# GpSimd waits at each tile of the dispatch until every row sent so far has landed

## The chip, the cores and the metric

The kernel runs on one core of a Trainium2 chip. The metric is the device time of one execution in microseconds (us), taken as the median of several runs. The engines are named as in the profile: PE is TensorE, PEld its weight loads, DVE is VectorE, ACT is ScalarE, POOL is GpSimd, and SP is SyncE, which here only issues DMAs.

## The reference

The input `x` is 2 x 2048 x 128 in float32, so there are 4096 tokens of 128 features. Two residual blocks follow each other, each with a layer norm of its own.

```python
x = x + attn(layernorm(x))     # a state-space layer (S4D) with a GLU and an output projection
x = x + ffn(layernorm(x))      # a mixture of experts: 14 routed, top 2, and 2 shared

# ffn, per token
gates  = softmax(xf @ router_w)                  # 4096 x 14
top_v, top_i = top_k(gates, 2)
masked = zeros.at[tokens, top_i].set(top_v);  masked /= masked.sum(-1) + 1e-9
expert(e, h) = silu((rmsnorm(h) * rms_w[e]) @ w1[e]) @ w2[e]     # 128 -> 256 -> 128
out    = sum over the two chosen e of masked[e] * expert(e, xf)  +  both shared experts
```

Only the two chosen experts of a token count, so the kernel sorts the 8192 pairs of token and expert by expert, and runs each expert on its own rows.

## The kernel before

The 4096 tokens stand in 32 tiles of 128 (`NT`), and 4 tiles are one chunk (`TILES`), so there are 8 chunks (`CH`). The program is written out by hand for each engine, with semaphores between the engines.

**First part.** The state-space layer is computed for all tokens. It takes the first 102 us and is not touched by the change.

**The chunk loop.** For each chunk PE, ACT and DVE do the GLU, the output projection, the second norm, and the routing. Step by step DVE finds the two experts of each token, counts the rows of each expert, and at L893 has the row numbers `pos` and the two gate weights of the chunk (`pos_ready`). ACT writes the normalised tokens twice, into `hx` (`hx_ready`, L1163): one copy for each of the two experts of a token. A row of `hx` has 130 floats: 128 features, the number of the row in the result, and the gate weight. `hx` and `pos` have a place for every tile, so no engine that fills them waits for the dispatch.

**The dispatch (L579 to L586), which the change touches.** POOL waits for a chunk, and then sends its 4 tiles. A tile takes two indirect DMAs (L584), one for each expert of a token. Each one scatters 128 rows of 130 floats from `hx` to the row numbers in `pos`, into the HBM buffer `xs_dram`, where every expert has a region of its own. That makes 64 indirect DMAs. Each adds 16 to the semaphore `rows_out` when it has landed. Before the change nothing on POOL waits for `rows_out`; the only reader is SP, at L443, which waits for all of it (16 * 2 * 32) ahead of the first block of rows that it loads from `xs_dram`.

**Beside the dispatch.** PE, ACT and DVE run the shared experts for the first 18 of the 32 tiles (L1486, L1505, L1230, L907). When the counts are known, SP (L432) and ACT (L1236) write 14 blocks of padding rows into `xs_dram`, behind the last row of each expert.

**The expert blocks.** The sorted rows are worked on in blocks of 128, 78 of them, in pairs. SP loads a block (L445, `xs_in`), PE turns two of them (L1583), multiplies with the first matrix (L1592) and the second (L1603), ACT copies and applies SiLU between, DVE scales with the gate weights (L980, `yb_ready`) and fetches the weights of the blocks to come (L961), and POOL scatters the result back into token order in `y_dram` (L590), 78 indirect DMAs in all. The remaining 14 tiles of the shared experts are woven into this part (L1564, L1571). PE's instructions are in one fixed order: it turns the first two pairs of blocks, does the first matrix of pair 0, turns pair 2, does the first matrix of pair 1 and the second matrix of pair 0, and so on. Nothing of the shared experts that is woven in here can come ahead of the first pair.

**The end.** When the last written block is in `y_dram`, SP loads it in token order (L463), DVE adds the two rows of each token (L1000, L1001), and SP writes the output (L468).

Of the kernel before, what the change touches and what calls it, by code (L numbers as in the profile page):

```python
# [43 lines left out]
def build_kernel(nc, x, in_w, in_b, log_dt, c_par, log_a, a_imag, d_skip, glu_w, glu_b,  # L44
# [41 lines left out]
    with ctx:  # L86
# [3 lines left out]
        def sem(name):  # L90
            return ctx.enter_context(nc.semaphore(name))
# [238 lines left out]
        rows_out = sem("rows_out")  # L330
# [49 lines left out]
        def _(sp):  # L380
# [47 lines left out]
            for e in range(0, SP_PADS, 4):  # L428
                _, ends = nc.values_load_multi_w_load_instructions(
                    ptab[0:1, e:min(e + 4, SP_PADS)], engines=[mybir.EngineType.SP], min_val=0, max_val=(NULL - 1) * P)  # L430
                for r in ends:
                    sp.dma_start(xs_dram.ap()[bass.ds(r, P), :], xinit[:]).then_inc(pads_out, 16)  # L432
# [5 lines left out]
            def load_rows(n, z0, routed=None):  # L438

                _, places = nc.values_load_multi_w_load_instructions(  # L440
                    btab[0:1, bass.ds(n, 4)], engines=[mybir.EngineType.SP], min_val=0, max_val=NULL)
                if routed is not None:
                    sp.wait_ge(rows_out, routed)  # L443
                for z, r in enumerate(places, z0):
                    sp.dma_start(xs[:, z, :], xs_rows[:, bass.ds(r, 1), :]  # L445
                                 .rearrange("p b c -> p (b c)")).then_inc(xs_in[z], 16)
# [3 lines left out]
            with sp.Fori(0, LOOPS) as it:  # L450
# [4 lines left out]

            sp.wait_ge(ltab_ready, 1)
            _, written = nc.values_load_multi_w_load_instructions(
                ltab[0:1, 0:STEP], engines=[mybir.EngineType.SP], min_val=16 * (ROUTES // P // STEP), max_val=16 * (NBLK // STEP))
            for z, r in enumerate(written):
# [16 lines left out]
        def _(pool):  # L476
# [102 lines left out]
            for c in range(CH):  # L579
                pool.wait_ge(hx_ready, c + 1)  # L580
                pool.wait_ge(pos_ready, c + 1)
                for i in range(TILES * c, TILES * c + TILES):
                    for k in range(2):
                        pool.indirect_dma_start(out=xs_dram.ap(), out_offset=bass.IndirectOffsetOnAxis(ap=pos[:, k, i:i + 1], axis=0),  # L584
                                                in_=hx[:, i, k, :], in_offset=None, bounds_check=NROW - 1,
                                                oob_is_err=False).then_inc(rows_out, 16)  # L586
# [1066 lines left out]
```

## Time and profile before

| what | us |
|---|---|
| median of 3 runs | 346.79 |
| lowest and highest of them | 342.51, 347.44 |
| the profiled execution, its own time | 343.58 |
| span of its instructions, first to last | 341.8 |

The profiled execution is one run of its own. Its span runs from the first to the last instruction, and the 1.8 us between 341.8 and 343.58 lie around that. All times in rows of the trace count from the start of the span. The granted TensorE clock is a share of the full 2.4 GHz, and its mean over the span is 0.905.

### The profile page before, as it was taken

What the parts mean: (1) busy time and instruction counts of PE and PEld (TensorE: products, weight loads), DVE (VectorE), ACT (ScalarE), POOL (GpSimd) and SP (SyncE); (2) the same over time, 40 slices, a digit from 0 to 9 for tenths busy, and PEclk for the clock granted to TensorE, in tenths of its full rate; (3) what the DMA queues carried; (4) which work ended last, traced back from release to release, by engine and by line L of the source; (5) the groups of instructions that cost most, each with busy time, mean ns of one, the idle gap of its engine ahead of it and who ended that gap; (6) DMA issues with size and microseconds to landing.
All of it is one profiled execution on the core that took longest, in us unless ns stands there. A gap on an engine that the chain in (4) does not pass through costs nothing.

```text
span 341.8 us, 9227 instructions
## 1 busy us (share of the span) xinstructions
PE 261.3 (76%) x2810; PEld 239.2 (70%) x2810; DVE 226.5 (66%) x838; ACT 169.2 (49%) x340; POOL 174.1 (51%) x231
## 2 busy tenths in 40 slices
PE   1891765644996667798669699999999999999800
PEld 0891654543874455677558699999999999999800
DVE  6999998899332766767786735154655555555584
ACT  1478355597664864666555722334344434444300
POOL 2689000000370036776777674066777777777720
PEclk9998589996899978969996789999999999999975
DMA  5790056899940001111111163322433334334399
GB/s 136 222 416 25 2 148 184 214 268 297 324 123 0 0 18 48 48 55 41 56 55 50 47 145 73 72 77 73 104 77 98 100 85 111 93 90 108 88 402 304
DMA packets 54576, 41.67 MB, mean 122 GB/s; under 512 B 6247, under 2 KB 50940, under 8 KB 54032
## 3 DMA queue, kind: packets, MB, share of 16 engines
q1 hardware_dynamic: 47552, 31.60, 32.5%
q0 software_dynamic: 4544, 8.47, 7.9%
q10 hardware_dynamic: 2448, 1.20, 1.6%
q8 instruction: 17, 0.28, 0.3%
q14 instruction: 15, 0.12, 0.1%
HBM read 29.14 MB, written 13.02 MB: 123 GB/s over the span
## 4 chain that ended last, share of the span: by engine, by line
PE 53%; DVE 21%; issue 8%; DMA 6%; ACT 4%; DVEq 2%; SPq 2%; POOL 1%; POOLq 0%; ACTq 0%
PE bank L1592 9%; PE bank L1603 9%; PE bank L1505 4%; PE bank L1428 3%; PE bank L1486 3%; PE bank L1571 3%; PE bank L1564 3%; PE bank L1320 2%; PE bank L1382 2%; PE bank L1583 2%; DMA area<-kp_dram 2%; SPq L414 2%; DVE stats L651 2%; DVE x_sb L1001 2%; DVE u L696 2%
## 5 line engine op out<-in xcount | busy, mean ns | idle before, releaser
L590 POOL DMA_INDIRECT y_dram<-area,ybi x78 | 77.2, 990 | 40.4 <-issue 22.0
L584 POOL DMA_INDIRECT xs_dram<-area x64 | 62.7, 980 | 44.7 <-issue 40.3
L961 DVE COPY v<-v 128x512 f32 x84 | 40.1, 477 | 31.1 <-issue 31.0
L1592 PE MATMUL bank<-xn,v 128*128 128x128 f32 x320 | 42.5, 276 | 0.3 <-DVE x_sb L907 0.3
L1603 PE MATMUL bank<-v,xn 128*128 128x128 f32 x312 | 41.2, 275 | 0.0
L1592 PEld LDWEIGHTS bank<-xn,v 128*128 128x128 f32 x320 | 38.9, 192 | 0.6 <-DVE x_sb L907 0.5
L1603 PEld LDWEIGHTS bank<-v,xn 128*128 128x128 f32 x312 | 38.0, 192 | 0.0
L1249 ACT ACTIVATE xn<-bank 128x512 f32<-128x512 f32 x40 | 23.9, 597 | 17.8 <-PE bank L1592 17.5
L1244 ACT COPY xn<-bank 128x256 f32<-128x256 f32 x41 | 15.1, 370 | 26.3 <-PE bank L1583 26.3
L1159 ACT ACTIVATE area<-x_sb,shift,tbuf 128x128 f32<-128x128 f32 x32 | 13.2, 482 | 22.9 <-DVE shift L897 22.8
L1486 PE MATMUL bank<-v 128*128 128x128 f32 x144 | 21.2, 298 | 0.0
L566 POOL TENSOR_TENSOR x_sb<-x_sb,outb_bc 128x1024 f32<-128x1024 f32 x4 | 9.3, 2370 | 21.7 <-PE bank L1382 21.7
L979 DVE COPY ybi<-area 128x2 uint32<-128x2 uint32 x39 | 7.2, 186 | 19.3 <-PE bank L1603 15.9
L1486 PEld LDWEIGHTS bank<-v 128*128 128x128 f32 x144 | 19.4, 211 | 0.0
L1428 PE MATMUL bank<-wT,v 128*128 128x128 f32 x64 | 11.9, 343 | 8.7 <-DVE v L784 8.7
L1373 PE MATMUL bank<-area,u 128*32 128x128 f32 x192 | 9.2, 371 | 10.7 <-DMA area<-kp_dram 10.1
L1428 PEld LDWEIGHTS bank<-wT,v 128*128 128x128 f32 x64 | 10.2, 243 | 9.9 <-DVE v L784 9.9
L554 POOL MEMSET cbig<- 128x128 f32 x1 | 0.2, 204 | 33.1 <-PE bank L1333 33.1
L1222 ACT ACTIVATE area<-bank 128x512 f32<-128x512 f32 x14 | 8.4, 598 | 17.2 <-PE bank L1564 17.2
L980 DVE TENSOR_TENSOR area<-bank,area 128x256 f32<-128x256 f32 x39 | 16.3, 417 | 0.0
L1373 PEld LDWEIGHTS bank<-area,u 128*32 128x32 f32 x192 | 7.6, 151 | 12.2 <-DMA area<-kp_dram 10.8
L1583 PE MATMUL bank<-ident,area 128*128 128x128 f32 x82 | 15.5, 273 | 0.0
(298 smaller groups left out, 636.8 us busy)
## 6 DMA issues: line engine op xcount, KB each, us to landing
area<-kp_dram SPq DMA_DIRECT2D x12, 512.0 KB, 6.9
area<-xs_dram SPq DMA_DIRECT2D x84, 65.0 KB, 1.9
area<-y_dram SPq DMA_DIRECT2D x8, 512.0 KB, 7.0
x_sb<-in_L_attn_x SPq DMA_DIRECT2D x4, 512.0 KB, 7.9
area<-ab_dram SPq DMA_DIRECT2D x2, 1024.0 KB, 6.0
xn<-ab_dram SPq DMA_DIRECT2D x2, 1024.0 KB, 11.1
xn<-kp_dram SPq DMA_DIRECT2D x4, 512.0 KB, 7.3
out_x<-x_sb SPq DMA_DIRECT2D x8, 256.0 KB, 6.2
```

The costliest lines, as they stand in the source:

```text
L584: pool.indirect_dma_start(out=xs_dram.ap(), out_offset=bass.IndirectOffsetOnAxis(ap=pos[:, k, i:i + 1], axis=0), in_=hx[:, i, k, :], in_of ...
L590: pool.indirect_dma_start(out=y_dram.ap(), out_offset=bass.IndirectOffsetOnAxis(ap=ybi[:, z:z + 1].bitcast(U32), axis=0), in_=yb[:, z, :], ...
L961: v.tensor_copy(wc[:, z % STEP], v1_flat.rearrange("p (w m) -> p w m", w=2)[:, :, bass.ds(r, HID)]).then_inc(wc_ready, 1)
L980: v.tensor_tensor(yb[:, z:z + 2], bank[4 + p % 2][:, 0:2 * D].rearrange("p (j d) -> p j d", j=2), xs[:, row:row + 2, D + 1:D + 2].broadcas ...
L1244: a.copy(xsT[:, p % 3], bank[p % 2][:, 0:2 * P]).then_inc(xt_ready, 1)
L1249: a.activation(act_sb[:, p % 3], bank[2 + p % 2][:], ACT.Silu).then_inc(act_ready, 1)
L1373: last = mm(bank[x_ // 4][32 * k:32 * k + 32, P * (x_ % 4):P * (x_ % 4) + P], u[:, h, :], hank[g][:, q, :], start=(x_ % 4 == 0), stop=Fals ...
L1428: last = mm(bank[4][:, P * q:P * q + P], aT[:, c % 2, P * q:P * q + P], wT[:, 3, :], start=True, stop=True)
L1486: last = mm(bank[in_bank(u_)][:, P * e:P * e + P], w1_sb[:, E + e // HC, P * (e % HC):P * (e % HC) + P], h0T[:, P * u_:P * u_ + P], start= ...
L1583: last = tr(bank[p % 2][:, P * j:P * j + P], xs[:, (2 * p + j) % UNROLL, 0:D], ident[:])
L1592: last = mm(bank[2 + p % 2][:, HID * j + P * c:HID * j + P * c + P], wc[:, (2 * p + j) % STEP, 1, P * c:P * c + P], xsT[:, p % 3, P * j:P ...
L1603: last = mm(bank[4 + p % 2][:, D * j:D * j + D], act_sb[:, p % 3, HID * j + P * c:HID * j + P * c + P], wc[:, (2 * p + j) % STEP, 0, P * c ...
```

## The change

In the loop over the tiles POOL gets a wait ahead of the two DMAs of every tile but the first: `rows_out` has to have the count of all the DMAs that were sent before. Tile `i` has `2 * i` DMAs ahead of it, and each adds 16.

```diff
                 for i in range(TILES * c, TILES * c + TILES):
+                    if i:
+                        pool.wait_ge(rows_out, 16 * 2 * i)
                     for k in range(2):
                         pool.indirect_dma_start(out=xs_dram.ap(), out_offset=bass.IndirectOffsetOnAxis(ap=pos[:, k, i:i + 1], axis=0),
                                                 in_=hx[:, i, k, :], in_offset=None, bounds_check=NROW - 1,
```

No instruction moves. Lines behind the place have numbers higher by 2 in the changed kernel (L584 becomes L586, L590 becomes L592). On POOL, at the start of the dispatch, stood before (the names in brackets are the semaphores that an instruction waits for):

```order
L576 MEMSET u 128x14 [waits pool_step]
L584 DMA xs_dram<-area 59264x130 [waits pos_ready,hx_ready,ids_ready]
L584 DMA xs_dram<-area 59264x130 x7
L584 DMA xs_dram<-area 59264x130 [waits pos_ready,hx_ready]
L584 DMA xs_dram<-area 59264x130 x7
```

Now stand there, on the same engine at the same place:

```order
L576 MEMSET u 128x14 [waits pool_step]
L586 DMA xs_dram<-area 59264x130 [waits pos_ready,hx_ready,ids_ready]
L586 DMA xs_dram<-area 59264x130
L586 DMA xs_dram<-area 59264x130 [waits rows_out]
L586 DMA xs_dram<-area 59264x130
```

The eight DMAs of a chunk, which stood behind one wait, are now four pairs, and the wait for `rows_out` stands ahead of each pair but the first of all. At a chunk's first tile it comes on top of the waits for `pos_ready` and `hx_ready`.

## Rows read from the trace of the kernel before

**Rows 1.** The page, part 4: the chain that ended last, by engine.
```profile
PE 53%; DVE 21%; issue 8%; DMA 6%; ACT 4%; DVEq 2%; SPq 2%; POOL 1%; POOLq 0%; ACTq 0%
```
**Rows 2.** POOL's timeline (start us, us, what, idle before and releaser), dispatch to first send.
```profile
124.62 1.23 POOL L584 DMA_INDIRECT xs_dram<-area  x1 [21.96 <-issue]
126.15 0.98 POOL L584 DMA_INDIRECT xs_dram<-area  x1 [0.30 <-issue]
127.43 0.97 POOL L584 DMA_INDIRECT xs_dram<-area  x1 [0.30 <-issue]
...
136.38 0.97 POOL L584 DMA_INDIRECT xs_dram<-area  x1 [1.59 <-DVE area L893]
...
209.18 0.97 POOL L584 DMA_INDIRECT xs_dram<-area  x1 [0.30 <-issue]
222.68 1.24 POOL L590 DMA_INDIRECT y_dram<-area,ybi  x1 [12.52 <-DVE area L980]
```
**Rows 3.** SP's timeline, 190 to 223 us: padding blocks, then the first loads.
```profile
196.91 8.76 SPq L432 DMA_DIRECT2D xs_dram<-xinit  x10
212.00 9.83 SPq L445 DMA_DIRECT2D area<-xs_dram  x12
```
**Rows 4.** PE's timeline, 215 to 222.7 us: shared experts, then the first expert blocks.
```profile
216.95 1.06 PE L1505 MATMUL bank<-v,u 128*128 128x128 f32 x8
217.85 0.60 PE L1583 MATMUL bank<-ident,area 128*128 128x128 f32 x4
218.74 1.13 PE L1592 MATMUL bank<-xn,v 128*128 128x128 f32 x8 [0.29 <-DVE x_sb L907]
219.70 0.38 PE L1583 MATMUL bank<-ident,area 128*128 128x128 f32 x2
219.92 1.06 PE L1592 MATMUL bank<-xn,v 128*128 128x128 f32 x8
220.81 1.06 PE L1603 MATMUL bank<-v,xn 128*128 128x128 f32 x8
```
**Rows 5.** Line L590 by itself: the sends of results, from issue to landing.
```profile
DMA to landing us min/median/max: 2.1/2.3/2.8
```
**Rows 6.** DVE's timeline: the row numbers of a chunk ready, and the first scaled block.
```profile
135.36 0.17 DVE L893 TENSOR_TENSOR area<-area,e 128x4 f32<-128x4 f32 x1
...
221.99 0.42 DVE L980 TENSOR_TENSOR area<-bank,area 128x256 f32<-128x256 f32 x1
```
**Rows 7.** Windows (from:to, length, busy us and instructions by engine, PEclk, DMA share, GB/s).
```profile
124.60:126.60 2.00, 2.00 (x9) 2.00 (x10) 0.47 (x5) 1.97 (x5) 1.68 (x2) 0.50 0.10 33
158.40:190.00 31.60, 25.27 (x160) 21.37 (x160) 24.20 (x153) 18.06 (x43) 23.53 (x24) 0.89 0.16 52
...
197.00:207.00 10.00, 10.00 (x82) 9.60 (x81) 2.97 (x19) 2.96 (x5) 7.56 (x9) 0.92 0.68 145
...
225.00:307.00 82.00, 82.00 (x736) 81.84 (x736) 46.21 (x135) 34.98 (x73) 59.34 (x61) 1.00 0.35 92
```
**Rows 8.** Line L445 by itself: the loads of blocks, from issue to landing.
```profile
DMA to landing us min/median/max: 1.8/1.9/2.0
```
**Rows 9.** PE's timeline, 120 to 127 us: a restart after an idle stretch.
```profile
124.60 2.08 PE L1428 MATMUL bank<-wT,v 128*128 128x128 f32 x8 [2.22 <-DVE v L784]
```
**Rows 10.** The chain that ended last, 318 to 328 us, in order of time.
```profile
320.32 1.96 DMA y_dram<-area,ybi
322.28 3.84 DMA area<-y_dram
```

## The prediction

> **What bounds the kernel now.** I read the chain of waits first. It gives PE about half of the time and POOL 1% [rows 1], and this is misleading for the present question, since POOL is nearly on the path at one place that the shares don't show. So I went to POOL's timeline. The 64 dispatch DMAs start at 124.62 us, the last at 209.18, and most of them stand 1.28 us apart (126.15 to 127.43): a record of 0.97 and a gap of 0.30 [rows 2]. The gap has no releaser; POOL sends as fast as it can. Only at the start of a chunk does it sometimes wait for DVE, as at 136.38, for 1.59. Its mean rate over the 63 steps, (209.18 - 124.62) / 63 = 1.34 us, says that it is limited by its own pace.
>
> Then I asked who waits for the end of the dispatch. SP has its padding blocks issued by 205.67 and loads the first rows at 212.00 [rows 3], 2.82 after the start of the last dispatch DMA and 1.85 after the end of its record. Only the count of landed rows can hold it there. PE is busy with the shared experts until 218.0 and starts the first matrix of pair 0 at 218.74 [rows 4]. From there to 307 PE is busy all the time at the full clock, 82.00 of 82.00 us between 225 and 307 [rows 7], while POOL's results go out beside it. The end hangs on the last of these [rows 10]. So everything after 218.74 is one block of work whose start depends on two things that come close together: PE's shared experts, and the dispatch.
>
> **The change: what is added.** Nothing is removed or moved. 31 waits come in, one ahead of each tile but the first. Behind the waiting instruction stand, on POOL, the rest of the dispatch and then all the sends of results. DVE and ACT don't notice, since `hx` and `pos` have room for all tiles; the chunk loop ends when it did. Those who notice are SP, which waits for all rows, and through it PE.
>
> The period of one tile was 2 x 1.28 = 2.56. It becomes the sum of three things, one after the other:
>
> First the step from a tile's first DMA to its second, 1.28 [rows 2].
>
> Second the landing of the second DMA, counted from its start. The trace gives no landing for the dispatch. The nearest row is that of the results, indirect DMAs of POOL as well, 128 rows of 512 B against 520 B: 2.1 at least, 2.3 in the median, 2.8 at most [rows 5]. The last dispatch DMA, with SP's reaction in it, gives 2.82 as an upper bound. I take 2.3, since the median comes from DMAs that follow each other at the same pace, and keep 2.1 and 2.8.
>
> Third the restart of POOL once its semaphore is there. At the start of a chunk DVE ends L893 at 135.36 + 0.17 = 135.53 [rows 6] and POOL's DMA starts at 136.38: 0.85. The first send of results starts faster: DVE ends at 222.41 [rows 6], POOL starts at 222.68, 0.27. I take 0.85, as it is the same instruction at L584 behind a wait of the same kind, and keep 0.27 as the lower end. Part of this restart was hidden before, when POOL prepared one DMA while the one ahead ran.
>
> The period is 1.28 + 2.3 + 0.85 = 4.43 instead of 2.56. At 18 us for a chunk POOL falls behind the chunk loop at once and never waits for DVE again.
>
> The Trainium skill, page "DMA: Bandwidth & Descriptors", section "Anatomy of one DMA — SWDGE (gpsimd) path", puts a DMA from POOL at about 2.0 us plus its bytes over 436 GB/s, most of it the write receipt of the target memory, and says that a semaphore wait is taken ahead of the issue; that speaks against waiting between tiles. For 66,560 bytes an estimate from this page is 2.15 us. The trace's 2.3 stands close [rows 5]; by the page's value the forecast would be 31 x 0.15 = 4.7 us lower.
>
> **The sum.** The first tile starts at 124.62, its second DMA 1.53 later (126.15), lands after 2.3, restart 0.85: the second tile starts at 129.30. Thirty periods later, at 129.30 + 30 x 4.43 = 262.2, the last tile starts. Its second DMA starts at 263.5. SP's first load follows some 2.5 after that (the landing and SP's reaction, below the 2.82 that it took before among other traffic): 266.0.
>
> To this comes traffic. Between 197 and 207 the padding blocks bring the DMA engines to a share of 0.68, against 0.16 in the long stretch ahead of it [rows 7]. Before, a slow landing there cost nothing, since POOL didn't look. Now two to three tiles (10 / 4.43) wait in that window. If each landing took twice its 2.3, that would be 5 us; if none suffered, 0. I take 2.5. SP's first load comes at 268.5 instead of 212.00, 56.5 later.
>
> **What hides it.** Before, the second matrix of pair 0 ended at 220.81 + 1.06 = 221.87, 9.87 after SP's first load. Was part of that PE being busy? Without the shared experts the same chain would run: 12 loads take SP 9.83 [rows 3], so the rows of pair 2, the fifth and sixth, are issued after 4 to 5 twelfths of that, 3.3 to 4.9, and land 1.9 later [rows 8]. PE's order demands that pair 2 is turned ahead of the first matrix of pair 1. With 0.38 for the turn and 2 x 0.89 for the two groups (220.81 - 219.92) [rows 4], the second matrix ends 7.4 to 9.0 after the first load. That would be a gain of 1 to 2.5.
>
> Against it stands the clock. PE will have stood idle from 218 to 270. After a mere 2.22 idle a group of eight matmuls took 2.08 [rows 9], in a stretch with a granted clock of 0.50 [rows 7], the 1.2 GHz level, and a like group takes 1.06 at 1.00, the 2.4 GHz level [rows 4]. Three or four groups at half speed cost 2.7 to 3.6. The two cancel within a microsecond or two; I set their sum at 0, between -2.5 and +3. So the slack that PE's shared experts seem to give is taken up.
>
> After that the work is the same instruction for instruction, and I shift it whole. Result: 343.58 + 56.5 = 400.1 by the profiled execution. The median of the runs shown is 3.2 above that execution, which would give 403.3. I forecast 401.
>
> **The rivals.** *Fast restart.* POOL resumes as at the first send of results, in 0.27. For it: the same kind of DMA did so. Against it: the chunk start at L584. The period is 3.85, 31 x 0.58 = 18 less: 383.
>
> *Slow landings.* The dispatch lands in 2.8, since its rows are scattered over 14 regions and are longer than 512 B, and the padding costs its 5. For it: the 2.82 at the end of the dispatch. Against it: that one has SP's reaction and other DMAs in it. 31 x 0.5 = 15.5 more, with which the sum is 416.
>
> *Not slower.* The rows have landed when POOL's record ends, so the wait finds its count there. The place is the tile boundary, and the price is whatever the wait instruction takes; the point from which it decides is a landing within the 1.28 that the next DMA takes to start anyway. Then the change doesn't do what it says: the dispatch ends at 212, as before, and the time is 343 to 347. For it: a record lasts 0.97, and no row shows a landing at L584. Against it: SP's 1.85 after the last record's end [rows 2, 3], and no send of results that landed in under 2.1. The Trainium skill, page "Perfetto Trace Analysis", section "DMA Instruction — SWDGE (GPSIMD)", says that the record of such a DMA ends when its descriptors are written and not when the data has moved; the trace agrees with 0.97 against 2.3 for the results.
>
> **How the numbers follow.** The forecast has a chance of 0.77, with a range of its own from 391 to 410. Fast restart has 0.08, slow landings 0.11, not slower 0.04. The range from 382 to 413 takes in the fast restart and leaves out most of the slow landings, the last rival, and a little of the forecast's tails, some 0.16 together. About 2% is what a measurement of this kernel can tell from no change. All cases but the last are slower by far more: slower 0.96. The last is within 2%, with a small rest for a gain that I can't name: same 0.03, faster 0.01.
>
> **What would show it.** In the profile of the changed kernel the dispatch DMAs should start in pairs: 1.28 within a pair, 3.15 from a pair's second to the next pair's first, with the landing named as releaser, and idle time ahead of that line near 100 us instead of 45. SP's first load should stand near 268, with the last dispatch DMA about 2.5 earlier. PE should have one gap from 218 to about 270, then a few groups at the 0.50 clock. The first send of results should come at 222.68 + 56.5 = 279, and from there to the end of the span 119 us as before (341.8 - 222.68). The forecast is wrong in the restart if the gap between pairs is near 2.6, in the landing if it is near 3.6, in the traffic term if tiles sent between 197 and 207 don't stand out, and in the shift if the stretch after SP's first load changes by more than 3.

## The result, and the profile after

The changed kernel takes 405.88 us in the median of 10 runs (403.18 to 408.24), beside 346.6 us for the kernel before in 10 runs. The ratio is 1.181, with a 95% interval from 1.1734 to 1.1887: slower, as forecast, and 405.88 lies in the range from 382 to 413, 5 over the forecast of 401. The slowest of the ten runs before took 350.22. Ratios and intervals in this document compare only the runs that stood in the faster of two states of the chip, while the medians beside them are of all runs, so they don't divide exactly (405.88 by 346.6 is 1.171). Its profiled execution took 406.03 us, with a span of 404.3.

The chain that ended last, by engine and line (the page's part 4). Compare it with [rows 1]:

```profile
PE 33%; DMA 26%; issue 14%; DVE 12%; POOL 9%; ACT 2%; SPq 2%; POOLq 1%; DVEq 1%; ACTq 0%
DMA xs_dram<-area 19%; POOL xs_dram L586 8%; PE bank L1594 7%; PE bank L1605 7%; PE bank L1322 3%; PE bank L1573 2%; PE bank L1566 2%; PE bank L1384 2%; PE bank L1585 2%; DMA area<-kp_dram 2%; PE bank L1311 2%; DVE stats L653 2%; DMA kp_dram<-xnT 1%; DMA area<-xs_dram 1%; DVE x_sb L1003 1%
```

The dispatch was not on the chain at all before: the 1% of POOL in [rows 1] are sends of results (L590) between 311 and 319 us. Now 19% of the span are landings of its DMAs, and 8% POOL's work on them. POOL's timeline answers to [rows 2]:

```profile
130.88 1.23 POOL L586 DMA_INDIRECT xs_dram<-area  x1 [24.56 <-issue]
132.41 0.98 POOL L586 DMA_INDIRECT xs_dram<-area  x1 [0.31 <-issue]
135.56 1.03 POOL L586 DMA_INDIRECT xs_dram<-area  x1 [2.18 <-DMA xs_dram<-area]
136.90 0.97 POOL L586 DMA_INDIRECT xs_dram<-area  x1 [0.30 <-issue]
139.96 0.97 POOL L586 DMA_INDIRECT xs_dram<-area  x1 [2.09 <-DMA xs_dram<-area]
...
272.95 0.97 POOL L586 DMA_INDIRECT xs_dram<-area  x1 [0.30 <-issue]
284.73 0.97 POOL L592 DMA_INDIRECT y_dram<-area,ybi  x1 [10.81 <-DVE area L982]
```

The DMAs come in pairs, 1.28 apart within a tile (136.90 less 135.56 is 1.34 after a long record, most others are 1.28) and 3.06 to 3.21 from a tile's second to the next tile's first, but for three steps of 3.32, 4.92 and 4.98. The chain in order of time takes one such period apart (start us, us, what):

```profile
135.56 1.03 POOL xs_dram L586
136.59 0.30 issue
136.90 2.28 DMA xs_dram<-area
139.18 0.02 issue
139.20 0.03 POOLq L586
139.23 0.51 issue
139.74 0.03 POOLq L586
139.77 0.19 issue
139.96 0.97 POOL xs_dram L586
```

The three terms of the period are there: the step to the second DMA, its landing of 2.28, and then 0.78 (139.18 to 139.96) until POOL's next DMA starts. In these 0.78 POOL's sequencer (POOLq) gets the semaphore and works towards the DMA, with a small register move for each of the tile's two DMAs. Before the change this work ran ahead. Its last move stands at 200.5, 8.7 us ahead of the last DMA; in the changed kernel the last stands at 271.5, and the first DMA of its tile starts at 271.68. The line before, and then the line now, with the landings that the trace of before could not show:

```profile
L584 POOLq MOVE  x64: 29/29/29, 123.7 to 200.5; - x64
```

```profile
L586 POOLq MOVE  x64: 29/29/29, 130.0 to 271.5; - x64
...
DMA to landing us min/median/max: 2.3/2.3/4.2
```

On SP's side the first load, in [rows 3] at 212.00, comes at 275.55, and SP's waits name what it waited for (us in total, times, longest):

```profile
275.55 22.72 SPq L445 DMA_DIRECT2D area<-xs_dram  x20
```

```profile
SPq L445 <- DMA xs_dram<-area: 60.9, 1, 60.9
```

Before, SP had waited 4.2 us for its padding blocks first (L434) and then only 0.6 for the dispatch:

```profile
SPq L434 <- DMA xs_dram<-xinit: 4.2, 1, 4.2
...
SPq L445 <- DMA xs_dram<-area: 0.6, 1, 0.6
```

PE stands idle for 55.58 us and starts at half speed. Its timeline answers to [rows 4]:

```profile
278.30 1.45 PE L1585 MATMUL bank<-ident,area 128*128 128x128 f32 x4 [55.58 <-DMA area<-xs_dram]
279.54 1.98 PE L1594 MATMUL bank<-xn,v 128*128 128x128 f32 x8
...
281.91 1.12 PE L1594 MATMUL bank<-xn,v 128*128 128x128 f32 x8
```

One group of eight takes 1.98, the next 1.12. The windows of these two stretches (columns as in [rows 7]) show the granted clock at 0.50 and then at 0.98, the levels of 1.2 and 2.4 GHz:

```profile
278.30:281.50 3.20, 3.07 (x13) 2.40 (x14) 0.00 (x0) 0.74 (x2) 0.00 (x0) 0.50 0.35 74
281.90:285.00 3.10, 3.10 (x30) 3.10 (x29) 0.80 (x3) 1.30 (x4) 0.27 (x1) 0.98 0.29 69
```

All runs can be read by four marks: the start of the dispatch, SP's first load, POOL's first send of results, and the end of the span. The last three columns are the lengths between them.

| kernel | dispatch starts | SP's first load | first send | span | dispatch | to first send | rest |
|---|---|---|---|---|---|---|---|
| before | 124.62 | 212.00 | 222.68 | 341.8 | 87.4 | 10.7 | 119.1 |
| before, second trace | 124.45 | 211.30 | 222.02 | 341.5 | 86.9 | 10.7 | 119.5 |
| changed | 130.88 | 275.55 | 284.73 | 404.3 | 144.7 | 9.2 | 119.6 |
| changed, second trace | 124.77 | 270.15 | 279.65 | 399.0 | 145.4 | 9.5 | 119.4 |
| one tile may be in flight | 126.98 | 213.36 | 222.32 | 342.0 | 86.4 | 9.0 | 119.7 |
| wait at a chunk's start | 124.65 | 221.78 | 231.52 | 350.8 | 97.1 | 9.7 | 119.3 |
| first DMA of the tile before | 125.92 | 231.52 | 240.49 | 361.8 | 105.6 | 9.0 | 121.3 |
| waits in chunk 0 only | 125.23 | 217.26 | 226.24 | 345.7 | 92.0 | 9.0 | 119.5 |
| wait ahead of every DMA | 124.97 | 325.06 | 335.25 | 454.8 | 200.1 | 10.2 | 119.6 |
| PE busy, 220 matmuls | 128.27 | 273.45 | 317.37 | 436.2 | 145.2 | 43.9 | 118.8 |
| PE busy, 125 matmuls | 127.33 | 273.04 | 283.26 | 402.2 | 145.7 | 10.2 | 118.9 |

From the start of the dispatch to the end of the span the kernel before takes 217.2 and 217.1 us, the changed one 273.4 and 274.2, so 56 to 57 us more. The dispatch is 57 to 58.5 longer, and the stretch to the first send takes 1.2 to 1.5 back.

### The profile page after: what moved, and what is told of

The parts are those of the page before. It is cut to its first block, busy times and chain, and to the rows that moved or that the text cites. A ratio compares the mean times of both kernels' runs of the same rounds, so it can differ in the third digit from the quotient of the medians.

```text
span 404.3 us, 9227 instructions
## 1 busy us (share of the span) xinstructions
PE 268.5 (66%) x2810; PEld 243.5 (60%) x2810; DVE 225.8 (56%) x838; ACT 169.7 (42%) x340; POOL 174.4 (43%) x231
## 4 chain that ended last, share of the span: by engine, by line
PE 33%; DMA 26%; issue 14%; DVE 12%; POOL 9%; ACT 2%; SPq 2%; POOLq 1%; DVEq 1%; ACTq 0%
DMA xs_dram<-area 19%; POOL xs_dram L586 8%; PE bank L1594 7%; PE bank L1605 7%; PE bank L1322 3%; PE bank L1573 2%; PE bank L1566 2%; PE bank L1384 2%; PE bank L1585 2%; DMA area<-kp_dram 2%; PE bank L1311 2%; DVE stats L653 2%; DMA kp_dram<-xnT 1%; DMA area<-xs_dram 1%; DVE x_sb L1003 1%
## 5 line engine op out<-in xcount | busy, mean ns | idle before, releaser
L586 POOL DMA_INDIRECT xs_dram<-area x64 | 62.9, 982 | 104.7 <-DMA xs_dram<-area 68.2
L592 POOL DMA_INDIRECT y_dram<-area,ybi x78 | 77.4, 993 | 39.5 <-issue 21.3
L1585 PE MATMUL bank<-ident,area 128*128 128x128 f32 x82 | 16.5, 285 | 56.1 <-DMA area<-xs_dram 56.0
L1585 PEld LDWEIGHTS bank<-ident,area 128*128 128x128 f32 x82 | 10.4, 147 | 57.0 <-DMA area<-xs_dram 56.8
L1594 PE MATMUL bank<-xn,v 128*128 128x128 f32 x320 | 43.5, 280 | 0.0
L1594 PEld LDWEIGHTS bank<-xn,v 128*128 128x128 f32 x320 | 39.9, 196 | 0.3
L1430 PE MATMUL bank<-wT,v 128*128 128x128 f32 x64 | 12.9, 365 | 9.1 <-DVE v L786 9.1
L1322 PE MATMUL bank<-ident,v 128*128 128x128 f32 x64 | 12.3, 368 | 4.9 <-issue 2.9
## 6 DMA issues: line engine op xcount, KB each, us to landing
xn<-ab_dram SPq DMA_DIRECT2D x2, 1024.0 KB, 10.7
```

The lines of the kernel that those rows point to most:

```text
L592: pool.indirect_dma_start(out=y_dram.ap(), out_offset=bass.IndirectOffsetOnAxis(ap=ybi[:, z:z + 1].bitcast(U32), axis=0), in_=yb[:, z, :], ...
L1322: last = tr(bank[4 + i % 3][:, P * q:P * q + P], v1[:, 2 * p:2 * p + 2].rearrange("p h r n -> p (h r n)"), ident[:])
L1430: last = mm(bank[4][:, P * q:P * q + P], aT[:, c % 2, P * q:P * q + P], wT[:, 3, :], start=True, stop=True)
L1585: last = tr(bank[p % 2][:, P * j:P * j + P], xs[:, (2 * p + j) % UNROLL, 0:D], ident[:])
L1594: last = mm(bank[2 + p % 2][:, HID * j + P * c:HID * j + P * c + P], wc[:, (2 * p + j) % STEP, 1, P * c:P * c + P], xsT[:, p % 3, P * j:P ...
```

## The experiments

**One tile may be in flight.** Every tile from the third on has a wait, not for the tile just ahead of it but for the one before that. Two semaphores by the tile's parity make the count certain, and SP waits for both (not shown).

```diff
-                    if i:
-                        pool.wait_ge(rows_out, 16 * 2 * i)
+                    if i >= 2:
+                        pool.wait_ge(rows_out[i % 2], 16 * 2 * (i // 2))
...
-                                                oob_is_err=False).then_inc(rows_out, 16)
+                                                oob_is_err=False).then_inc(rows_out[i % 2], 16)
```

> Every tile still has a wait, but for the rows of the tile before the last one, so one tile may be in flight. My theory (a wait costs what is left of the landing, 2.3 us, and of the restart, 0.8 us, after POOL could have gone on): the rows waited for landed 1.28 + 2.3 + 0.8 = 4.4 us after the start of their tile, and POOL itself needs 5.1 us for two tiles, so no wait holds it: the time of the kernel before, about 347 us, within 1%. Rival (the wait itself costs the restart, as POOL can't prepare the next DMA behind a wait): 31 x 0.55 to 0.85 = 17 to 26 us more, 364 to 373 us.

345.23 us beside 344.35, ratio 0.9971 (0.9912 to 1.0031): the same. The rival falls: 30 wait instructions cost nothing where the rows have landed by the time that POOL could go on. POOL's waits still name landings as what came last ahead of 20 DMAs:

```profile
POOL xs_dram L587 <- DMA xs_dram<-area: 7.9, 20, 1.0
```

That is 0.4 each, little over the ordinary gap of 0.30, and the dispatch is as long as before. A releaser named here is not yet a price.

**First DMA of the tile before.** A tile waits for one landing that has started 1.28 earlier. There is a semaphore for each of the two DMAs of a tile, and SP waits for both (not shown).

```diff
-                        pool.wait_ge(rows_out, 16 * 2 * i)
+                        pool.wait_ge(rows_out[0], 16 * i)
...
-                                                oob_is_err=False).then_inc(rows_out, 16)
+                                                oob_is_err=False).then_inc(rows_out[k], 16)
```

> Every tile waits for the first DMA of the tile before it, and not for the second. My theory: the first DMA lands 2.3 us after its start, restart 0.8, so a tile has a period of 3.1 instead of 2.55: 31 x 0.55 = 17 us, with 2 or 3 us for slow landings: 364 to 367 us. Rival (restart is the price, 0.85 at each wait whatever it waits for): 31 x 0.85 = 26, 373 us. Rival (the price belongs to the stop and not to the landing): 57 more, as in the changed kernel, 404 us.

363.83 us, ratio 1.0544 (1.0421 to 1.0668). POOL's timeline has a period of 3.09 (129.25 to 132.34):

```profile
129.25 0.97 POOL L587 DMA_INDIRECT xs_dram<-area  x1 [0.83 <-DMA xs_dram<-area]
130.53 0.97 POOL L587 DMA_INDIRECT xs_dram<-area  x1 [0.30 <-issue]
132.34 0.97 POOL L587 DMA_INDIRECT xs_dram<-area  x1 [0.84 <-DMA xs_dram<-area]
```

That is landing plus restart, 2.3 and 0.8, counted from the tile's first DMA. Both rivals fall: neither the restart alone nor the stop as such is the price. What counts is how much of landing and restart is left when POOL could go on. The dispatch is 18.5 longer, as the theory has it; in the time, 1.7 of that is given back behind SP's first load (9.0 in place of 10.7), and a rest of 121.3, some 2 more than in the other rows, makes up for it. The theory had neither, and why the rest is longer stays open.

**Wait at a chunk's start.** Seven waits in place of 31.

```diff
-                    if i:
+                    if i and i % TILES == 0:
                         pool.wait_ge(rows_out, 16 * 2 * i)
```

> The wait stands only at the first tile of the chunks 1 to 7. My theory: 7 x 1.85 = 13 us, of which the 3.6 us that POOL stood idle for DVE at the chunk starts of the kernel before are given back, so SP's first load comes 9 to 10.5 us later, and the time is 8 to 9 us over the kernel before, about 355 us. Rival (PE's shared experts, busy until 218 us, hide the first 6 us or so): 350 us or less. Rival (a stop costs more than the one landing, such as a slow first DMA after it): over 362 us.

353.56 us, ratio 1.0292 (1.0217 to 1.0368). The dispatch is 10 us longer, as expected, and the time 9. POOL's waits:

```profile
POOL xs_dram L586 <- DMA xs_dram<-area: 15.5, 7, 2.4
```

Seven stops of 2.2 each, where the ordinary gap is 0.30, make 13.4; the waits for DVE at chunk starts are gone from the list and give some 3.6 back. PE's shared experts do not hide six of it: the stretch to the first send falls from 10.7 to 9.7.

**Wait ahead of every DMA.** 63 waits.

```diff
-                    if i:
-                        pool.wait_ge(rows_out, 16 * 2 * i)
                     for k in range(2):
+                        if i or k:
+                            pool.wait_ge(rows_out, 16 * (2 * i + k))
```

> A wait for everything sent ahead of every DMA but the first, 63 waits. My theory: one DMA takes 2.3 for the landing and 0.8 for the restart, 3.1 us, so 64 of them take 198 us, SP's first load stands 115 us later than before, some 5 us for slow landings included, and the time is 455 to 465 us. Rival (within a tile the second DMA's descriptors are what the landing waits for, so that single DMAs land much faster, under 1.5 us): 2.3 us a DMA, under 415 us.

458.12 us in two runs, ratio 1.3349. In POOL's timeline the DMAs stand 3.07 apart (134.48 less 131.41):

```profile
131.41 0.97 POOL L586 DMA_INDIRECT xs_dram<-area  x1 [2.10 <-DMA xs_dram<-area]
134.48 0.97 POOL L586 DMA_INDIRECT xs_dram<-area  x1 [2.10 <-DMA xs_dram<-area]
```

So a lone DMA lands no faster than the second of a pair. 63 waits cost 113 us of dispatch (200.1 less 87), 1.79 each; 31 cost 57.6 and 58.3 (144.7 and 145.4 less 87.1), some 1.87 each, with a few slow landings among them. Each wait pays, and the price is nearly the same whether one or two DMAs stand ahead of it.

**Waits in chunk 0 only.**

```diff
-                    if i:
+                    if 0 < i < TILES:
                         pool.wait_ge(rows_out, 16 * 2 * i)
```

> Only the tiles 1 to 3 have their wait. My theory: the dispatch of chunk 0 ends 3 x 1.85 = 5.5 us later, and the idle time at later chunk starts (1.59, 1.83 and 1.07 us, of which 0.3 each is the ordinary gap) falls away, so the dispatch ends 2 us later and the time rises by 0.5 to 2 us: 347 to 349 us, no difference that can be measured. Rival (each wait costs its price wherever it stands): 5.5 us more, 352 us.

347.49 us beside 344.35, ratio 1.0092 (1.004 to 1.0143), 3 us: between the two. The dispatch is 4.6 to 5.1 us longer (92.0 less 87.4 and 86.9), and not 2. POOL stops for 2.11, 2.52 and 2.09 in chunk 0, which is 5.8 above the ordinary gap. I had counted on getting 3.6 back from the idle time at the starts of chunks 1, 3 and 6. It did close there (141.50, 161.91, 194.40), but a new one opened at the start of chunk 5, where before there was none:

```profile
141.50 0.97 POOL L586 DMA_INDIRECT xs_dram<-area  x1 [0.30 <-issue]
...
161.91 0.97 POOL L586 DMA_INDIRECT xs_dram<-area  x1 [0.30 <-issue]
...
184.06 1.10 POOL L586 DMA_INDIRECT xs_dram<-area  x1 [2.02 <-DVE area L895]
...
194.40 0.97 POOL L586 DMA_INDIRECT xs_dram<-area  x1 [0.30 <-issue]
```

The chunk loop has a pace of its own in each execution (in the second trace of the kernel before, chunk 6 has no idle time either), so the idle time in one trace is no fixed store. Of the rival's 5.5 us most came true in the dispatch; what kept the time at 3 is the stretch to the first send, 9.0 in place of 10.7, where PE's shared experts cover 1.7.

**PE kept busy.** Behind the last shared expert of the woven part the changed kernel gets matmuls into a part of a bank that nobody reads.

```diff
+            for _ in range(220):
+                mm(bank[7][:, 2 * P:4 * P], ident[:], u_flat[:, 3584:3840], start=True, stop=True)
```

> The changed kernel, with 220 more matmuls of 256 columns on PE between the shared experts and the first expert block, some 48 us of work into a bank that nobody reads, so that PE isn't idle while the dispatch ends. My theory (the clock that falls while PE stands idle takes 1 to 2 us of the gain behind SP's first load): the first groups of eight matmuls run at 1.06 us and not 1.98, the stretch from SP's first load to the first send of results falls from 9.2 to between 7.5 and 8.5 us, and the time by 1 us against the changed kernel, about 404 to 405 us. Rival (the first groups wait for SP's loads and not for the clock): 9.2 us as in the changed kernel, and 405.9 us. If PE's extra work lasts beyond the dispatch, the time is longer and says nothing.

438.04 us: the extra work took 95.13 us and not 48 (each of these float32 matmuls stands in the trace as two, 440 for the 220), PE came to its first expert block at 312.54, long after SP's first load at 273.45, and so by the expectation's own word the run tells nothing on the time. With 125 in place of 220:

> As the run with the busy PE, with 125 more matmuls in place of 220: by that run (95.13 us for 220) they take 54 us, from 218 to 272, and end within a few us of SP's first load. My theory (the clock that falls while PE stands idle takes 1 to 2 us of the gain behind SP's first load): the first groups of eight matmuls run at 1.06 us, the stretch from SP's first load to the first send of results falls from 9.2 to between 7.5 and 8.5 us, and the time by 1 us against the changed kernel. Rival (the first groups wait for SP's loads and not for the clock): 9.2 us, and the time of the changed kernel.

401.49 us, ratio to before 1.1658 (1.1511 to 1.1805); the changed kernel on the same chip took 403.32. The extra work ended 5 us too early, and that was enough for the clock to fall (PE's timeline):

```profile
216.59 54.12 PE L1564 MATMUL bank<-u,ident 128*128 128x256 f32 x250
275.69 0.66 PE L1588 MATMUL bank<-ident,area 128*128 128x128 f32 x2 [4.97 <-DMA area<-xs_dram]
...
277.10 1.91 PE L1597 MATMUL bank<-xn,v 128*128 128x128 f32 x8
...
279.38 1.91 PE L1597 MATMUL bank<-xn,v 128*128 128x128 f32 x8
```

Two groups run at 1.91, near the 1.98 of the half clock (the granted clock from 277.1 to 281 is 0.50), and the stretch to the first send is 10.2, longer than the changed kernel's 9.2. So neither expectation came true; PE was not kept busy to the end. The median is 1.8 below the changed kernel's all the same, but the four runs of each overlap (399.89 to 404.19, and 400.73 to 404.90).

The other runs show the price of the clock. In the kernel with one tile in flight PE worked until shortly before SP's first rows landed, and its timeline has groups near 1.06, with PE waiting 0.97 for the rows of pair 2:

```profile
217.22 1.12 PE L1595 MATMUL bank<-xn,v 128*128 128x128 f32 x8
219.31 0.41 PE L1586 MATMUL bank<-ident,area 128*128 128x128 f32 x2 [0.97 <-DMA area<-xs_dram]
219.56 1.06 PE L1595 MATMUL bank<-xn,v 128*128 128x128 f32 x8
```

Its stretch is 9.0. In the run that waits for the first DMA of the tile before, PE stood idle for 11.64 us, the first group ran at half speed and the second did not, and the stretch is 9.0 too:

```profile
235.54 1.91 PE L1595 MATMUL bank<-xn,v 128*128 128x128 f32 x8
...
237.73 1.06 PE L1595 MATMUL bank<-xn,v 128*128 128x128 f32 x8
```

So the first slow group costs next to nothing: it fills time in which PE at the full clock waits for rows. The stretch grows with the slow groups behind it: 9.0 and 9.0 with none (one tile in flight, waits in chunk 0), 9.0 and 9.2 with one (first DMA of the tile before, changed kernel), 9.5 and 9.7 with one and part of a second (changed kernel's second trace, wait at a chunk's start), 10.2 and 10.2 with two and part of a third (wait ahead of every DMA, and this run). The clock costs 0 to 1.2 here. How long PE had stood idle doesn't order these runs: it was 111.39 and 4.97 in the last two.

**Both kernels again.**

> The changed kernel as it is, beside the kernel before on the same chip. The dispatch started at 130.88 us in its first trace and at 124.62 in that of the kernel before, though nothing ahead of it differs. My theory (that is the execution's own, by where the granted clock of the first part falls): the dispatch starts between 124 and 129 here, and from its start to the end of the span it is 273 us, 56 over the 217.2 of the kernel before. Rival (the change lengthens the first part): the dispatch starts at 130 or later again.

> The kernel before as it is, for a second trace of it. My theory: from the start of the dispatch to the end of the span 217 us within 2 us, and a start of the dispatch anywhere between 124 and 130 us. Rival (the first part of this kernel is always the shorter one): a start between 124 and 125 us.

The changed kernel took 403.32 us beside 346.02, ratio 1.1742 (1.1598 to 1.1885). Its dispatch starts at 124.77 this time, so the 130.88 of the first trace is no work of the change. From there to the end it is 274.2, and 217.1 in the second trace of the kernel before. That kernel's dispatch starts at 124.45, in the span that its rival named too; one trace can't tell those two apart. That the granted clock of the first part makes the difference fits all eleven traces: the seven with a mean granted clock of 0.91 to 0.93 between 80 and 124 us start the dispatch by 125.92, and the four with 0.78 to 0.89 at 126.98 or later. No run sets that clock, so a cause is not shown. The two traces of the changed kernel (columns as in [rows 7]):

```profile
80.00:124.00 44.00, 33.81 (x342) 25.59 (x343) 22.54 (x87) 26.56 (x48) 9.98 (x8) 0.78 0.52 144
```

```profile
80.00:124.00 44.00, 29.71 (x302) 22.83 (x302) 25.13 (x107) 28.08 (x52) 9.98 (x8) 0.92 0.46 128
```

## Why the prediction was right, and which of its terms were off

**The place and the mechanism.** Right. POOL is held at each tile by the landing of the tile's own rows, nothing but SP waits behind it, and the rest is shifted whole (119.1 and 119.5 before, 119.6 and 119.4 after). One reading was too short: it was not only the count of landed rows that held SP until 212.00. Of the time from 205.67 on, 4.2 us were the padding blocks, and only the last 0.6 the dispatch. As the dispatch still came last, the shift doesn't change.

**The period.** 1.28 + 2.3 + 0.85 = 4.43 was forecast. Measured are 1.28, 2.28 to 2.45 for all landings in the chain but two, and 0.78, together 4.39 where the landing is 2.33 (139.96 to 144.35, the next tile). The choice among the restarts decided: 0.27 from the first send of results would have given 383 us. The 0.85 came from the same instruction behind a wait, and that was the right row. Why the results start faster was not tried; that their wait sits at the DMA itself, and not at a register move ahead of it, is an argument only. The price estimated from the Trainium skill, page "DMA: Bandwidth & Descriptors", section "Anatomy of one DMA — SWDGE (gpsimd) path", 2.15 us, is a little under the 2.3 measured here.

**The traffic.** The term was 2.5 us for landings that are slower than 2.3. Two of the changed kernel's landings were, by 1.9 and 1.8, together 3.7; in its second trace it was three (4.09, 4.41 and 2.84), together 4.4. So the term was too small. The padding is one source, as foreseen: the landing of 4.20 falls in the time of the padding blocks (201.44 to 209.54), and so do those of 4.09 and 4.41 in the second trace (196.27 to 204.55). The other was not foreseen, a landing of 4.13 from 159.12, where POOL then stood for 3.89. More on it is at the end.

```profile
159.12 4.13 DMA xs_dram<-area
...
205.19 4.20 DMA xs_dram<-area
```

```profile
164.04 0.97 POOL L586 DMA_INDIRECT xs_dram<-area  x1 [3.89 <-DMA xs_dram<-area]
```

The dispatch as a whole, from its start to SP's first load, was forecast at 268.5 - 124.62 = 143.9 and measured at 144.7 and 145.4.

**What hides it.** Here the prediction was off. The gain behind SP's first load, 1 to 2.5 without PE's shared experts, was set against a clock price of 2.7 to 3.6, and their sum at 0. By its own terms that sum is a loss of 0.2 to 2.6, and the 4.9 in the working of the gain are six twelfths of 9.83, not five. Measured: the stretch fell from 10.7 to 9.2 and 9.5, a gain of 1.2 to 1.5. The gain had its right size (10.7 to 9.0 at the full clock, 1.7); the clock was the term that was too large, 0.2 to 0.5 in these two traces and at most 1.2 in any. The error was to let three or four groups run at the half clock, and to count each in full. In the changed kernel it was one (1.98), in its second trace one and part of a second (1.92 and 1.49), and the first of them fills time in which PE at the full clock waits for the rows of pair 2.

**The sum.** The steps gave 56.5 from the profiled execution; the traces show 56.2 (273.4 less 217.2) and 57.1 (274.2 less 217.1). That it is met so closely is in part luck: the late landings took more than their 2.5, and the gain behind SP's first load, set at 0, gave about as much back. The medians show 59.3, and 57.3 in the second comparison. The forecast of 401 stood between the two bases, 343.58 and 346.79, and nearer to the lower. With the median as its base it would have been 403.3. What is left to 405.88 may be the first part, whose length differs by 6 us between the two traces of the changed kernel and goes with its granted clock. What sets that clock, and whether the first part is longer in the mean for the changed kernel, stays open.

**The rivals.** The fast restart and the slow landing are refuted by the period. Not slower is refuted by the landing of 2.3, which is longer than the 1.28 from which it would have decided. The 416 of the slow landings holds the 15.5 of the landing alone; with the padding at 5, which that rival names, it is 2.5 more.

## What to carry to other kernels

A wait between DMAs of one queue costs what is left of the landing and of the restart once the engine could go on, at each wait: here some 1.8 to 1.9 us, 31 times over. If something must be held back, let it wait one step behind, as with one tile in flight, which cost nothing. Before counting on cover, look at what starts after the stop: here a dispatch that didn't stand on the chain at all had 1.7 us of cover, and the 31 waits put 57 on it.

## What the runs showed of the hardware that was not expected

A single landing can be late almost without other traffic. The DMA that starts at 159.12 in the changed kernel landed after 4.13 us instead of 2.3. Of its 32 packets 29 had moved by 161.05. Then a packet of instructions moved (0.02 MB, on queue q8), and the last packets of the DMA came only behind it, after 161.4, when a landing of 2.3 would have been complete. The three stretches are 160.2 to 161.05, 161.05 to 161.4, and 161.4 to 163.25 (queue, kind, packets, MB, share):

```profile
q0 software_dynamic: 29, 0.06, 22.1%
```

```profile
q8 instruction: 1, 0.02, 15.7%
q0 software_dynamic: 1, 0.00, 0.2%
```

```profile
q0 software_dynamic: 2, 0.00, 1.6%
```

Two other traces have the same, with 125 and with 220 more matmuls: landings of 4.11 from 177.06 and of 3.9 from 156.46, each with one instruction packet and with the last packets behind it. Where the instruction packet came behind all bytes of the DMA, as in the landing from 215.80 of the changed kernel, it took 2.30. That the packet makes the landing late fits this, but no run moved it. Before the change such a delay is not seen in the time, as POOL does not look; with a wait at each tile it is paid in full.
